# A transformer block on one core: the second half of a chunk's tokens four slots behind the first, the attention's residual sum as one VectorE operation, and the first small loads on SyncE's queue

## The edit

The job lists are dealt out anew: `wo`, `xa` and `up` of the second 256 tokens come four to six slots after those of the first, and `up 6`, `up 7`, `down 2` and `down 3` move to slots 0 to 6 of the next chunk. In the last chunk `up 6` and `up 7` stand in slot 15 and the two `down` jobs between the last transposes and value products.

The attention's layer norm is no longer written out. Before, ScalarE wrote the normalised `zn`, and GpSimd added it to `x1`. After, one VectorE operation per 128 tokens reads the product from PSUM and computes `product * rstd + x1`; the shift by the mean is left out there and added to the shift of the last layer norm. (The layer norm between them takes out a per-token constant.)

Ten small loads that ScalarE issued at its start are issued by SyncE behind the first large loads. The low parts of `wq1`, `wo`, `wq2` and `wq3` are computed on GpSimd where VectorE did it. Some of SyncE's transfers change places.

```diff
 JOBS = {
-    0: [(OLD, ("up", 7)), (NOW, rope("q", 1, 1))],
-    1: [(OLD, ("down", 2)), (NOW, rope("q", 1, 2))],
-    2: [(OLD, ("down", 3)), (NOW, rope("q", 1, 3))],
+    0: [(OLD, ("up", 6)), (NOW, rope("q", 1, 1))],
+    1: [(OLD, ("up", 7)), (NOW, rope("q", 1, 2))],
+    2: [(NOW, rope("q", 1, 3)), (OLD, ("down", 2))],
     3: [(NOW, rope("q", 2, 0)), (NOW, rope("k", 2))],
     4: [(LAST, ("ot", 0)), (LAST, ("ot", 1)), (NOW, rope("q", 2, 1))],
-    5: [(LAST, ("wo", 0)), (LAST, ("wo", 1)), (NOW, rope("q", 2, 2))],
-    6: [(NOW, rope("q", 2, 3))],
+    5: [(NOW, rope("q", 2, 2)), (LAST, ("wo", 0))],
+    6: [(NOW, rope("q", 2, 3)), (OLD, ("down", 3))],
     7: [(NOW, rope("q", 3, 0)), (NOW, rope("k", 3))],
-    8: [(NOW, rope("q", 3, 1)), (LAST, ("xa", 0)), (LAST, ("xa", 1))],
-    9: [(LAST, ("up", 0)), (LAST, ("up", 1)), (NOW, rope("q", 3, 2))],
-    10: [(LAST, ("up", 2)), (LAST, ("up", 3)), (NOW, rope("q", 3, 3)), (NEXT, ("xn", 0))],
-    11: [(NEXT, ("xn", 1)), (LAST, ("down", 0)), (NEXT, rope("k", 0))],
-    12: [(LAST, ("down", 1)), (NEXT, rope("q", 0, 0)), (NEXT, rope("q", 0, 1))],
-    13: [(LAST, ("up", 4)), (NEXT, rope("q", 0, 2)), (NEXT, ("vt", 0))],
-    14: [(LAST, ("up", 5)), (LAST, ("up", 6)), (NEXT, rope("q", 0, 3)), (NEXT, ("vw", 0))],
+    8: [(NOW, rope("q", 3, 1)), (LAST, ("xa", 0))],
+    9: [(NOW, rope("q", 3, 2)), (LAST, ("wo", 1)), (LAST, ("up", 0))],
+    10: [(LAST, ("up", 1)), (NOW, rope("q", 3, 3)), (NEXT, ("xn", 0))],
+    11: [(NEXT, ("xn", 1)), (LAST, ("up", 2)), (LAST, ("up", 3)), (NEXT, rope("k", 0))],
+    12: [(LAST, ("down", 0)), (NEXT, rope("q", 0, 0)), (NEXT, rope("q", 0, 1))],
+    13: [(LAST, ("down", 1)), (NEXT, rope("q", 0, 2)), (NEXT, ("vt", 0))],
+    14: [(LAST, ("xa", 1)), (LAST, ("up", 4)), (LAST, ("up", 5)), (NEXT, rope("q", 0, 3)), (NEXT, ("vw", 0))],
     15: [(NEXT, rope("k", 1)), (NEXT, rope("q", 1, 0))],
 }
...
+LAST_OF_FINAL = {11: [("up", 2), ("up", 3)], 12: [("down", 0)], 13: [("down", 1), ("xa", 1)],
+                 14: [("up", 4), ("up", 5)], 15: [("up", 6), ("up", 7)]}
...
         def _(sp):
...
                 load_tables(1)
+                small_loads()
                 load_wq(2)
                 load_x(0, True)
...
         def _(pe):
...
             transposes(NC - 1, SLOTS - 2, FINAL)
             values(NC - 1, SLOTS - 3, FINAL, 1, NC // 2 - 1)
+            job(NC, epilogue[0])
             transposes(NC - 1, SLOTS - 1, FINAL)
             values(NC - 1, SLOTS - 2, FINAL, 1, NC // 2 - 1)
+            job(NC, epilogue[1])
             values(NC - 1, SLOTS - 1, FINAL, 1, NC // 2 - 1)
...
         def _(act):
...
-                elif kind == "wo":
-                    act.wait_ge(shift_done[1], count(c, label, "wo", n))
-                    for i in range(2):
-                        e = normalise(1, zn[:, 2 * n + i, :], ps[:, i * D:(i + 1) * D], 2 * n + i)
-                    e.then_inc(taken["wo"], 1)
...
-            small_loads()
...
         def _(dve):
...
+            def residual(c, f, plan):
+                (label, (kind, n)), bank, _ = plan
+                dve.wait_ge(ld_x1[f], c * 16 + 16 * (label + 1))
+                held(dve, rstd_done[1], count(c, label, "wo", f))
+                for i in range(2):
+                    t = 2 * f + i
+                    e = V.scalar_tensor_tensor(x1[:, t, :], ring[bank][:, i * D:(i + 1) * D], rstd[:, 1, t:t + 1],
+                                               x1[:, t, :], ALU.mult, ALU.add)
+                e.then_inc(taken["wo"], 1)
...
+            for i, plan in enumerate(epilogue[2:]):
+                item(NC, plan)
                 if plan[0][1] == ("wo", 1):
-                    stats_x1(NC, 0)
-                item(NC, plan)
+                    for f in range(2):
+                        residual(NC, f, epilogue[2:][i - 1 + f])
+                        stats_x1(NC, f)
...
         def _(pool):
...
+                    held(pool, y_shift, c * 2 + (2 * label + f + 1))
+                    pool.wait_ge(shift_done[1], count(c, label, "wo", f))
+                    G.tensor_tensor(nmr[:, 3, 2 * f:2 * f + 2], nmr[:, 3, 2 * f:2 * f + 2], nmr[:, 1, 2 * f:2 * f + 2],
+                                    ALU.add).then_inc(shift_done[3], 1)
...
-            def residual(c, plan):
-                label, (kind, n) = plan[0]
-                pool.wait_ge(ld_x1[n], c * 16 + 16 * (label + 1))
-                pool.wait_ge(taken["wo"], count(c, label, kind, n))
-                G.tensor_tensor(x1[:, 2 * n:2 * n + 2, :], x1[:, 2 * n:2 * n + 2, :], zn[:, 2 * n:2 * n + 2, :],
-                                ALU.add).then_inc(x1_done, 1)
...
+            def split_weight(name):
+                pool.wait_ge(w_hi, WSEQ.index(name) + 1)
+                for src, parts in weight(name):
+                    e = G.tensor_tensor(parts[1], src, parts[0], ALU.subtract)
+                e.then_inc(w_lo_late, 1)
```

More of the change, by code:

```diff
@@ L57 @@
 JOBS = {
-    0: [(OLD, ("up", 7)), (NOW, rope("q", 1, 1))],
-    1: [(OLD, ("down", 2)), (NOW, rope("q", 1, 2))],
-    2: [(OLD, ("down", 3)), (NOW, rope("q", 1, 3))],
+    0: [(OLD, ("up", 6)), (NOW, rope("q", 1, 1))],
+    1: [(OLD, ("up", 7)), (NOW, rope("q", 1, 2))],
+    2: [(NOW, rope("q", 1, 3)), (OLD, ("down", 2))],
     3: [(NOW, rope("q", 2, 0)), (NOW, rope("k", 2))],
     4: [(LAST, ("ot", 0)), (LAST, ("ot", 1)), (NOW, rope("q", 2, 1))],
-    5: [(LAST, ("wo", 0)), (LAST, ("wo", 1)), (NOW, rope("q", 2, 2))],
-    6: [(NOW, rope("q", 2, 3))],
+    5: [(NOW, rope("q", 2, 2)), (LAST, ("wo", 0))],
+    6: [(NOW, rope("q", 2, 3)), (OLD, ("down", 3))],
     7: [(NOW, rope("q", 3, 0)), (NOW, rope("k", 3))],
-    8: [(NOW, rope("q", 3, 1)), (LAST, ("xa", 0)), (LAST, ("xa", 1))],
-    9: [(LAST, ("up", 0)), (LAST, ("up", 1)), (NOW, rope("q", 3, 2))],
-    10: [(LAST, ("up", 2)), (LAST, ("up", 3)), (NOW, rope("q", 3, 3)), (NEXT, ("xn", 0))],
-    11: [(NEXT, ("xn", 1)), (LAST, ("down", 0)), (NEXT, rope("k", 0))],
-    12: [(LAST, ("down", 1)), (NEXT, rope("q", 0, 0)), (NEXT, rope("q", 0, 1))],
-    13: [(LAST, ("up", 4)), (NEXT, rope("q", 0, 2)), (NEXT, ("vt", 0))],
-    14: [(LAST, ("up", 5)), (LAST, ("up", 6)), (NEXT, rope("q", 0, 3)), (NEXT, ("vw", 0))],
+    8: [(NOW, rope("q", 3, 1)), (LAST, ("xa", 0))],
[5 more added lines that the diff above has]
+    14: [(LAST, ("xa", 1)), (LAST, ("up", 4)), (LAST, ("up", 5)), (NEXT, rope("q", 0, 3)), (NEXT, ("vw", 0))],
     15: [(NEXT, rope("k", 1)), (NEXT, rope("q", 1, 0))],
 }
-LAST_OF_FINAL = {11: [("down", 0)], 12: [("down", 1), ("up", 4)], 13: [("up", 5), ("up", 6), ("up", 7)],
-                 14: [("down", 2), ("down", 3)]}
+LAST_OF_FINAL = {11: [("up", 2), ("up", 3)], 12: [("down", 0)], 13: [("down", 1), ("xa", 1)],
+                 14: [("up", 4), ("up", 5)], 15: [("up", 6), ("up", 7)]}
 ROPE_ORDER = [job[1] for wanted in (NEXT, NOW) for n in range(SLOTS) for label, job in JOBS[n]
@@ L94 @@
 PROLOGUE = [job for n in range(SLOTS) for job in JOBS[n] if job[0] == NEXT]
-EPILOGUE = [(LAST, (kind, n)) for kind, n in [("ot", 0), ("ot", 1), ("wo", 0), ("wo", 1), ("xa", 0)]
+EPILOGUE = [(OLD, ("down", 2)), (OLD, ("down", 3))] + [(LAST, (kind, n)) for kind, n in [("ot", 0), ("ot", 1), ("wo", 0), ("wo", 1), ("xa", 0)]
             + [("up", n) for n in range(4)] + [("xa", 1), ("down", 0), ("down", 1)]
@@ L236, in build @@
         shift_done = {i: sem(f"ln{i}_shift") for i in (1, 2, 3)}
+        y_shift = sem("network_shift")
         xn_done = sem("x_normalised")
-        z_done = sem("attention_normalised")
-        x1_done = sem("x1_done")
         x1n_done = sem("x1_normalised")
@@ L253, in build @@
         w_lo = sem("weights_low")
+        w_lo_late = sem("later_weights_low")
         fill_step = sem("fill_steps")
@@ L262, in build @@
         out_v = out.rearrange("b (c f t p) d -> (b c) f p t d", p=P, f=2, t=2)
-        high_at = {0: ("wk", "wq0"), 4: ("wv",), 8: ("wq1",)}
-        low_at = {0: ("wk",), 2: ("wq0",), 4: ("wv",), 8: ("wq1",)}
+        BY_POOL = WSEQ[3:]
+        high_at = {0: ("wk", "wq0"), 4: ("wv",), 6: ("wq1",)}
+        low_at = {0: ("wk",), 2: ("wq0",), 4: ("wv",)}
+        low_at_pool = {8: ("wq1",)}
         after_slot = {0: "wo", 1: "wq2", 2: "wq3"}
@@ L274, in count, with low_done @@
             return c * per + (label * per + n + 1)
+        def low_done(name):
+            return (w_lo_late, BY_POOL.index(name) + 1) if name in BY_POOL else (w_lo, WSEQ.index(name) + 1)
         def sets(c, n):
@@ L391, in load_wq @@
                 if g >= 2:
-                    sp.wait_ge(w_lo, WSEQ.index(f"wq{g - 2}") + 1)
+                    sp.wait_ge(*low_done(f"wq{g - 2}"))
                 sp.dma_start(wq_st[:, g % 2, :, :],
@@ L402, in store, with small_loads @@
                 sp.dma_start(at, yo[:, 2 * f:2 * f + 2, :]).then_inc(stored[f], 16)
+            def small_loads():
+                for r in range(REP):
+                    sp.dma_start(wo_st[(r // 2) * 64:(r // 2 + 1) * 64, r % 2, :],
```

(108 more changed lines are left out.)

## The computation

```python
def attn(x):
    q, k, v = rope(x @ wq), rope(x @ wk), x @ wv          # k, v shared by 4 query heads
    a = softmax(q @ k.T / sqrt(128) + mask)
    return (a @ v) @ wo
def ffn(x):
    x2 = relu(x @ w_up + b_up + x @ w_up_lora_a @ w_up_lora_b)
    return x2 @ w_down + b_down + x2 @ w_down_lora_a @ w_down_lora_b
x = x + layernorm(attn(layernorm(x)))
x = x + layernorm(ffn(layernorm(x)))
```

## The kernel as it stood

| what | value |
|---|---|
| time, median of 3 runs | 857.41 us (856.49 to 857.64) |
| time of the profiled execution | 856.92 us |
| its span | 855.1 us |
| busy share of the span | PE 87%, DVE 71%, ACT 65%, POOL 55% |
| PE busy, 0 to 40 us | 18.5 of 40 us |
| PE busy, 310 to 410 us | 93.85 of 100 us |
| PE busy, 800 to 830 us | 15.92 of 30 us, granted clock 0.60 |

### Profiler output for the unedited kernel

How to read it: one execution, slowest core, us unless ns; L and a number is a source line. 1 busy time by engine, 2 the same in 40 slices (tenths; PEclk the granted TensorE clock), 3 DMA queues, 4 the chain that set the end, 5 groups by cost and what they waited for, 6 DMA issues and landing times.

```text
span 855.1 us, 17865 instructions
## 1 busy us (share of the span) xinstructions
PE 745.7 (87%) x5922; PEld 656.8 (77%) x5922; DVE 605.3 (71%) x1291; ACT 552.2 (65%) x1274; POOL 466.5 (55%) x443
## 2 busy tenths in 40 slices
PE   0878798899998999799898999799998999799466
PEld 0657677698886988698786988688887988689466
DVE  3678568776787678876697678876787676874444
ACT  2567567686668586686667676686768586674232
POOL 0546324774567565774468565775567564773121
PEclk9979999999999999999999999999999999999669
DMA  6341212101330023101241023100341013100100
GB/s 188 99 106 21 70 39 62 34 15 31 67 88 16 10 52 75 32 15 40 41 101 16 16 50 71 38 15 16 67 104 18 6 25 73 36 14 14 49 2 25
DMA packets 133805, 39.63 MB, mean 46 GB/s; under 512 B 117424, under 2 KB 131648, under 8 KB 133712
## 3 DMA queue, kind: packets, MB, share of 16 engines
q1 hardware_dynamic: 129632, 37.93, 19.8%
q10 hardware_dynamic: 4080, 0.51, 0.4%
HBM read 15.11 MB, written 4.19 MB: 23 GB/s over the span
## 4 chain that ended last, share of the span: by engine, by line
PE 50%; ACT 19%; DVE 16%; issue 9%; POOL 3%; ACTq 2%; DMA 0%; DVEq 0%; POOLq 0%; SPq 0%
PE ring L572 36%; PE ps_s L535 6%; ACT turned L802 5%; ACT prob L776 4%; ACT turned L801 3%; ACT scratch L843 3%; PE ps_t L545 3%; DVE qrot L1023 3%; DVE nmax L905 3%; DVE xa L970 2%; DVE st L950 1%; DVE p_l L909 1%; ACT p_h L783 1%; DVE xt_l L1043 1%; PE ps_v L561 1%
## 5 line engine op out<-in xcount | busy, mean ns | idle before, releaser
L1163 POOL TENSOR_TENSOR turned<-turned,cs 128x512 f32<-128x512 f32 x160 | 205.3, 1291 | 173.3 <-ACT turned L802 173.2
L776 ACT ACTIVATE prob<-ps_s,nmax 128x128 f32<-128x128 f32 x512 | 145.8, 369 | 89.6 <-DVE nmax L905 89.6
L801 ACT ACTIVATE turned<-ring 64x512 f32<-64x512 f32 x160 | 95.0, 594 | 86.4 <-PE ring L572 82.8
L1023 DVE TENSOR_TENSOR qrot<-ring,cs 128x512 f32<-128x512 f32 x128 | 88.2, 689 | 79.7 <-ACT turned L802 79.6
L535 PE MATMUL ps_s<-kall,qrot 128*128 128x128 f32 x1024 | 143.2, 283 | 0.0
L535 PEld LDWEIGHTS ps_s<-kall,qrot 128*128 128x128 f32 x1024 | 127.2, 194 | 0.4
L572 PE MATMUL ring<-xt_h,wq_h 128*128 128x512 f32 x256 | 108.9, 425 | 5.3 <-DVE qrot L1023 3.5
L1188 POOL TENSOR_TENSOR rstd<-vareps,minus_half 128x2 f32<-128x2 f32 (+1 forms) x56 | 42.1, 751 | 120.5 <-DVE vareps L960 120.3
L1168 POOL TENSOR_TENSOR x_l<-scratch,x_h 128x512 fp32r<-128x512 f32 x56 | 71.8, 1282 | 59.8 <-DVE x_h L1055 59.8
L572 PE MATMUL ring<-xt_l,wq_h 128*128 128x512 f32 x256 | 103.5, 404 | 0.0
L572 PE MATMUL ring<-xt_h,wq_l 128*128 128x512 f32 x256 | 102.7, 401 | 0.0
(11 more groups left out here) (113 smaller groups left out, 1738.5 us busy)
## 6 DMA issues: line engine op xcount, KB each, us to landing
kall<-kall SPq DMA_DIRECT2D x160, 64.0 KB, 2.3
vwin<-vnat SPq DMA_DIRECT2D x144, 38.2 KB, 2.0
xa<-in_L_attn_x SPq DMA_DIRECT2D x8, 512.0 KB, 4.3
scratch<-in_L_attn_x SPq DMA_DIRECT2D x16, 256.0 KB, 2.8
out<-scratch SPq DMA_DIRECT2D x16, 256.0 KB, 2.1
scratch<-in_L_attn_wq SPq DMA_DIRECT2D x4, 512.0 KB, 5.9
oall<-oall SPq DMA_DIRECT2D x14, 128.0 KB, 2.4
cs<-in_tables SPq DMA_DIRECT2D x2, 512.0 KB, 9.0
```

The source lines that it names most:

```text
L776: e = nc.scalar.activation(prob[:, n % 2, k, :], ps_s[n % 2][:, k, :], ACT.Exp, bias=nmax[:, n % 2, k:k + 1])
L801: nc.scalar.activation(turned[0:64, n % 2, :], ps[64:128, :], ACT.Copy)
L1023: V.tensor_tensor(rotated(n), in_blocks(tile, ring[bank][:, :]), in_blocks(tile, cs[:, (half + label) % 2, 0, :]), ALU.mult).then_inc(take ...
L1163: G.tensor_tensor(turned[:, n % 2, :], turned[:, n % 2, :], cs[:, (half + label) % 2, 1, :], ALU.mult).then_inc(sin_done, 1)
```

## Expected

Limits were taken as ScalarE's load issuing in the prologue and PE in the steady part; 857.4 - 7.5 (prologue) - 5 (steady part) - 3 (end) = 842 us, range 832 to 851.

## Measured

Change in run time: +1.0%.

The changed kernel took 865.96 us (median of 4 runs, 864.41 to 866.84) against 857.1 us before: a ratio of 1.0102, 95% interval 1.0083 to 1.0121. It is slower by 1.0%. The forecast was 842 us.

The account below looks back on a forecast made before the run.

Parts of the forecast that it names:

- the steady part: Repeating chunks: PE is the limit, its work unchanged; 0.8 us gained per chunk for six chunks, 5 us.
- The prologue: Start of the kernel: ScalarE's ten loads hold the first projection, which could start near 13.5 us, not 21.4; 7.5 us gained.
- Only its waits can go: Steady chunks: PE, busy 93.85 of 100 us, keeps its work, so only its waits can change, by shrinking.
- the row that was counted on: Steady chunks: PE's wait for low parts of attention's output and second norm's, 7.0 us in 500, 1.4 per chunk.
- The strongest way to the other side: Seven chunks: a product reaching PE before its operands holds the scores 2.5 us each, ending near 867 us; slower: 0.09.
- The end: Last chunk and drain: copy and GpSimd's sum leave the chain, mostly given back; two products fill PE's idle time; 3 us.

## Afterwards

### Why the prediction was wrong

**The main cause.** The new list of slot 14 puts the transposes of the second norm (`xa 1`) and the two products that read them (`up 4`, `up 5`) next to each other on TensorE. With no other work between, TensorE idles 3.2 us in every chunk until ScalarE and VectorE have evicted the transposes, and in five of the six steady chunks its clock stands at 1.2 GHz at the restart or within 1.5 us behind it. With only the order inside that slot changed, so that 1.8 us of other work, a projection and value transposes, stands between, the kernel took 843.9 us instead of 865.96 (857.1 before), and the six steady chunks 577.3 us instead of 595.8 (575.5 before). That one line is worth 18.5 us there, against the 20.3 us that the steady part lost, about half as idle time and half as busy time, most of it the clock. It is not all that the lists changed: with the slot in order TensorE still idles more than before the change (47.7 us against 37.3, part of it records that the trace lacks), and stands less at the lower clock (10.2 us against 20.5).

**The prologue: right.** The step was that ScalarE's issuing of ten loads held the first projection, and that it would start near 13.5 us; it started at 13.21 us, 8.2 earlier, where 7.5 were counted (21.4 less 13.5 would have been 7.9). Part of that was spent for a while: GpSimd needs 2.99 us for the low part of `wq1` where VectorE needed 1.29, TensorE waits 3.4 us for it, and the first scores begin 32.3 us into the run against 37.4, 5.1 earlier only. By slot 4 of the second chunk the gain is 8.0 us again.

**The steady part: the step that failed.** The prediction said that TensorE's work does not change and that only its waits can go, and counted 0.8 us gained per chunk, 5 us in all. The chunks lost 20.3 us. It took more than half of the 7.0 us for which TensorE waited, in 500 us, for the low part of an evicted product as something that separating the halves would remove, and did not read the order inside the new slots, where the diff shows producer and reader side by side. That wait rose to 16.2 us, and three others appeared or grew: 12.0 us for the bank that VectorE's sum frees, 7.6 for the normalised input of the transposes, 4.4 for the next chunk's input. "Only its waits can go" was the error: in a fixed order a wait is made by what stands between producer and reader, and a new list can make waits as well as remove them. One it did remove, and the prediction had not read it: before, the scores waited 2.9 us per chunk for a rotary sum on GpSimd, 11.6 us in four chunks of the same 500 us, more than the row that was counted on. After, no such wait is over 1.1 us. With the old lists put back and the sum left on VectorE the longest was 2.2 us, so the sum's move off GpSimd did not do it alone.

**With that one slot in order** the kernel took 843.9 us, near the 842 that were forecast, but not by the forecast's sum: the steady chunks still gained nothing (577.3 us against 575.5, with one `down` job less in them), and the start and the end gave 13.8 us where 10.5 were counted.

**The strongest way to the other side** was exactly this: a product that reaches TensorE before its operands, 2.5 us per chunk, ending near 867 us. The mechanism came true, with a wait of 3.2 us per chunk. That the time, 866 us, came so near is luck in part: 17.5 us of waiting and no gain at the end were counted; measured were 20.3 us, in which the clock and three more waits have their share, and 4.8 us gained in the last chunk and the epilogue. It was given a chance of 0.09, though twelve of sixteen slots are dealt anew.

**The end: right in direction.** 3 us were counted; the last chunk gained 4.5 and the epilogue 0.3. In the epilogue the step held that most of the shorter chain is given back: from the end of the output projection to the MLP's first product the chain fell from 11.4 to 8.5 us, but the projections of both halves now stand ahead of it, 5.4 us where one took 2.9. One row was misread on the way: of the two copies that ScalarE made in this chain, the prediction named the second norm's (1.02 us), which is still there; the attention's (1.03 us) is the one that left, so the sum is unharmed. The last chunk took 74.0 us; with the old lists and the old orders of the epilogue and of SyncE put back it took 76.7, so some 2.7 of the 4.5 us come from the new order of work, and no run shows which of its moves gave them.

**The sum on VectorE** was not the cause. With the old lists put back and the sum left on VectorE the kernel took 846.5 us, and the six chunks 576.7 us against 575.5 before. With the new lists it is even needed: with the normalised copy and GpSimd's sum put back the kernel took 902.4 us. The trace shows ScalarE then waiting for the norm's factors in the middle of its order, 28.1 us in 500, and TensorE at the lower clock for 61.4 us of the six chunks; what each is worth was not tested.

**Not every wait on the list is worth its length.** With the second half's output projection moved to the end of slot 9, the 12.0 us wait for the bank was gone and the time was the same: 866.8 us. The waits behind it, for the low parts of the next chunk's input and of evicted products, grew by 7.0 and 6.0 us. The pair's wait in slot 14 was worth twice what its entry in the list shrank by (18.5 us against 9.0), most of the other half being the clock.

The Trainium skill says in "Perfetto Trace Analysis", section Optimizing Tensor Performance, that independent matmul groups should rotate through banks so that the eviction of one overlaps the matmuls of the next. The trace agrees, with the stress on independent: the four banks rotate here, but the group behind the transposes reads what is being evicted, and 3.2 us of idle time stand between.

What stays open: what the three other waits cost together in the steady chunks, which with slot 14 in order still took 1.8 us longer than before for 24 matmuls less, and whether filling the slots of the other three waits as well would bring the kernel under 843.9 us. Only the one wait for the bank was tried, without slot 14 in order.

### What to carry to other kernels

When a fixed order of work is dealt anew, go through the new list for each producer and its first reader on the same engine, and count the work that stands between them against the eviction and whatever the evicting engine still has ahead of it; here 1.3 us of eviction became 3.2 us of wait. Then price a wait with what follows it: test by filling the gap, since of two similar entries in the waits, halving one was worth 22 us of the time and removing the other nothing.

### What was not expected of the hardware

After 3.23 us without work TensorE's granted clock stood at 0.50 for the next 2.8 us, and its 256-column matmuls took 0.41 us instead of 0.28 and started 0.21 us apart instead of 0.12. The Trainium skill, "TensorE: Matmul & The Clock Gate", Part 1, gives an idle array 1.2 GHz and a busy one 2.4; this trace agrees with both levels. In the six steady chunks that was 27.3 us at the lower level in the changed kernel, against 20.5 before and 10.2 with slot 14 put in order. Before the change each stretch at the lower level came with a wait of 2.9 us, one per chunk; after it, one wait of 3.23 us in six was followed by none. So a short wait that repeats can cost about as much again in busy time, where no view of waits shows it.

The same load of a vector of 1 KB, repeated over 128 partitions, took ScalarE's sequencer 4.29 us to issue and SyncE's 3.70; the load of the down scales took 4.26 and 1.81 us.
